# The residual stored early, the weighted rows added to it in memory by GpSimd's transfers

## What was changed

Once the residual is complete and the last expert weights have been issued, SyncE stores all eight tiles of `x_res` to the output. At the end VectorE makes only the products `s1 * y`. GpSimd, once that store has landed, issues six transfers that add `y` to the output in device memory, one for each group of `LAST`. SyncE issues no stores at the end and waits for the six transfers.

```diff
@@ SyncE, after the last expert weights are issued
+            o_v = out.rearrange("(t p) d -> p t d", p=P)
+            eng.wait_ge(sem("s_spr"), 4)
+            eng.dma_start(o_v, x_res[:, :, :]).then_inc(sem("s_base"), 16)
             for k in range(NBLK):
@@ SyncE, at the end
-            o_v = out.rearrange("(t p) d -> p t d", p=P)
-            for n, (t, w) in enumerate(LAST):
-                eng.wait_ge(sem("s_final"), n + 1)
-                eng.dma_start(o_v[:, t:t + w, :], routed[:, t:t + w, :]).then_inc(sem("s_out"), 16)
             eng.wait_ge(sem("s_out"), 16 * len(LAST))
@@ VectorE, result(n)
                 dve.wait_ge(sem("s_g1"), n + 1)
-                link(tt(y[:, v, :], s1[:, v, :], y[:, v, :], ALU.mult))
-                tt(routed[:, v, :], y[:, v, :], x_res[:, v, :], ALU.add).then_inc(sem("s_final"), 1)
+                tt(y[:, v, :], s1[:, v, :], y[:, v, :], ALU.mult).then_inc(sem("s_final"), 1)
@@ GpSimd, after its last indirect transfer
+            o_v = out.rearrange("(t p) d -> p t d", p=P)
+            pool.wait_ge(sem("s_base"), 16)
+            for n, (t, w) in enumerate(LAST):
+                pool.wait_ge(sem("s_final"), n + 1)
+                nc.gpsimd.dma_start(o_v[:, t:t + w, :], y[:, t:t + w, :], accum_op=ALU.add).then_inc(sem("s_out"), 16)
```

## What the kernel has to compute

```python
x = x + s * g                                   # layer 0: the residual that the change stores early
xn = _layernorm(x, axis=-1)
s = _L1_attn_ref(xn, ...)                       # recurrence, then layer norm
g = _silu(_L1_ffn_ref(xn, ...))                 # silu(routed expert + shared expert)
x = x + s * g                                   # the output
```

## Where the time went without the edit

| | before |
|---|---|
| median of three runs | 476.73 us |
| the profiled execution's own time | 478.27 us |
| its span in the profile | 476.1 us |
| TensorE matmul busy | 444.9 us (93%) |
| VectorE busy | 310.5 us (65%) |
| ScalarE busy | 263.1 us (55%) |
| GpSimd busy | 198.5 us (42%) |
| last matmul group ends | 468.67 us |
| last VectorE instruction ends | 473.68 us |

### Profiler output for the unedited kernel

One profiled execution on the slowest core, in us unless ns is written; L12 is line 12 of the kernel. 1 busy time (PEld: TensorE's weight loads), 2 busy tenths in 40 slices (PEclk: granted clock), 3 DMA queues, 4 the chain that ended last, 5 costly groups with the idle time before them and its releaser, 6 DMA issues.

```text
span 476.1 us, 8320 instructions
## 1 busy us (share of the span) xinstructions
PE 444.9 (93%) x2408; PEld 297.8 (63%) x2408; DVE 310.5 (65%) x1083; ACT 263.1 (55%) x673; POOL 198.5 (42%) x275
## 2 busy tenths in 40 slices
PE   3999998999999999999999999999899999999992
PEld 2766556766766666766666688744565566666661
DVE  6199677767767868899999625555564366223587
ACT  2544526676667676788878531077942276352122
POOL 2067447777786766711110001027601583132130
PEclk9999998999999999999999999999999999999999
DMA  8990270756845010010000049891110111110032
GB/s 276 216 286 3 46 209 15 108 81 83 116 76 81 23 45 3 1 45 2 2 0 1 3 149 389 296 380 55 58 33 13 33 44 46 57 34 12 23 110 89
DMA packets 35784, 42.15 MB, mean 89 GB/s; under 512 B 10176, under 2 KB 29760, under 8 KB 35232
## 3 DMA queue, kind: packets, MB, share of 16 engines
q1 hardware_dynamic: 34496, 38.58, 31.5%
q0 software_dynamic: 1104, 3.02, 1.8%
q10 hardware_dynamic: 144, 0.07, 0.1%
HBM read 27.22 MB, written 6.04 MB: 70 GB/s over the span
## 4 chain that ended last, share of the span: by engine, by line
PE 64%; DVE 14%; issue 6%; ACT 5%; DMA 4%; POOL 3%; SPq 2%; DVEq 0%; ACTq 0%
PE ps L1591 14%; PE ps L1605 8%; PE ps L1483 6%; PE ps L1266 5%; PE ps L226 4%; PE ps L233 4%; PE ps L1389 4%; PE ps L1338 3%; PE ps L225 3%; PE ps L1302 3%; SPq L401 2%; PE ps L1279 2%; DMA R<-R 2%; DVE EXP L255 2%; DVE R L246 2%
## 5 line engine op out<-in xcount | busy, mean ns | idle before, releaser
L269 POOL TENSOR_SCALAR MB<-MB,ri 128x128 f32<-128x128 f32 (+1 forms) x128 | 70.4, 562 | 34.1 <-DVE ri L261 33.6
L279 ACT ACTIVATE MB<-MB,mx 128x128 f32<-128x128 f32 (+1 forms) x128 | 57.1, 447 | 46.1 <-DVE mx L246 45.9
L246 DVE CUSTOM_DVE_ANT_0 MB<-ps,tables 128x128 f32<-128x128 f32 (+1 forms) x128 | 40.3, 353 | 25.4 <-PE ps L226 25.3
L1591 PE MATMUL ps<-EXP,rope_feat 128*128 x120 | 54.2, 594 | 0.2 <-issue 0.2
L279 ACT ACTIVATE R<-R,mx 128x128 f32<-128x128 f32 (+1 forms) x128 | 49.2, 446 | 9.3 <-DVE mx L246 9.1
L735 DVE TENSOR_TENSOR MB<-MB,ps 128x512 f32<-128x512 f32 x23 | 15.8, 685 | 56.6 <-ACT MB L1243 29.6
L1243 ACT ACTIVATE MB<-ps 128x512 f32<-128x512 f32 x23 | 13.7, 597 | 61.4 <-PE ps L1591 61.3
L255 DVE COPY EXP<-ps 128x384 f32<-128x384 f32 x80 | 43.7, 547 | 2.2 <-PE ps L233 2.2
L882 POOL TENSOR_TENSOR rstd<-ve,half_neg 128x2 f32<-128x2 f32 x12 | 9.2, 769 | 77.8 <-DVE ve L488 77.8
L246 DVE CUSTOM_DVE_ANT_0 R<-ps,tables 128x128 f32<-128x128 f32 (+1 forms) x128 | 39.3, 353 | 2.3 <-issue 1.2
L1591 PEld LDWEIGHTS ps<-EXP,rope_feat 128*128 128x128 f32 x120 | 22.5, 190 | 24.3 <-issue 23.9
(11 more groups left out here) (253 smaller groups left out, 1025.9 us busy)
## 6 DMA issues: line engine op xcount, KB each, us to landing
EXP<-in_w_gu SPq DMA_DIRECT2D x8, 1024.0 KB, 11.3
R<-R SPq DMA_DIRECT2D x64, 64.0 KB, 2.0
EXP<-in_w_dn SPq DMA_DIRECT2D x8, 512.0 KB, 11.8
EXP<-in_w_nope SPq DMA_DIRECT2D x1, 2048.0 KB, 10.5
EXP<-in_w_o SPq DMA_DIRECT2D x1, 2048.0 KB, 14.4
EXP<-xn SPq DMA_DIRECT2D x16, 128.0 KB, 4.6
EXP<-EXP SPq DMA_DIRECT2D x16, 128.0 KB, 4.8
MB<-sorted_rows SPq DMA_DIRECT2D x15, 128.5 KB, 2.0
```

The costliest lines, as they stand in the source:

```text
L246: last = nc.vector.tensor_tensor_reduce(out=c.scr[l % c.scr_depth][:, lo:hi], in0=ps[:, c.banks[l % c.depth], lo:hi], in1=mask[:, lo:hi], ...
L269: last = nc.gpsimd.tensor_scalar(v[:, lo:hi], v[:, lo:hi], ri[:, at, k + q:k + q + 1], 1.0, ALU.mult, ALU.mult)
L279: last = nc.scalar.activation(c.prob[l % c.prob_depth][:, lo:hi], c.scr[l % c.scr_depth][:, lo:hi], ACT.Exp, bias=c.least(l, q), scale=-1. ...
L1591: last = mm_(ps[:, bank, :], rows(k), weight(m, k * 2 * FF + w * FF, FF), start=(k == 0), stop=(k == 1))
```

## Forecast, written ahead of the run

VectorE bounded the end before, GpSimd's one-by-one transfers after: last issue 472.1 + 3 x 1.3 = 476.0 us, landing 478.5 us, perhaps 0.4 us later, plus 0.7 us, given as 479.4 us; forecast 479.8 us, range 477.3 to 482.8 us.

## Timing with the edit

The edit cost 0.76% of the run time.

The kernel after takes 480.59 us (median of nine runs, 479.57 to 481.19), the kernel before, beside it on the same chip, 476.57 us. The two medians are 4.0 us apart; the ratio over all runs is 1.0076, with a 95% interval of 1.0055 to 1.0096, so by the ratio the change costs about 3.6 us.

The account below looks back on a forecast made before the run.

Parts of the forecast that it names:

- The early store of the residual costs nothing.: Mid-kernel, at about 310.5 us behind the last expert weights: SyncE's residual store should be free, its next loads coming long after.
- Leaving out the sums takes 2.2 us from VectorE's part.: After the last matmul: without sums, VectorE's products end at about 471.5 us in place of 473.68 us, 2.2 us less.
- GpSimd needs 2.3 us for the transfer of two tiles and 1.3 us from one to the next of one tile, and is the bound.: At the end: two-tile transfer from 469.8 to 472.1 us, then 1.3 us between issues; last starts at 476.0 us.
- The last transfer lands 2.5 us after its issue began, perhaps 0.4 us later by the addition.: Last output transfer: issued at 476.0 us, lands at 478.5 us, perhaps 0.4 us later because output is read and added to.
- 0.7 us from the last landing to the end of the span.: Kernel's very end: 0.7 us after the last landing, giving a span end of 479.4 us, 3.3 us more than before.
- The strongest way to the other side: At the end: plain transfers keep GpSimd about 0.4 us, last issue 471.6 us, time about 475.3 us; chance of faster 0.10.

## Review

### Why the prediction was right in sign and size, and where its steps missed

The forecast was 479.8 us, slower; measured were 480.59 us and a ratio of 1.0076 (1.0055 to 1.0096).

The main cause, outright: GpSimd's transfers add to the output instead of overwriting it, and at the kernel's end nothing hides that. With the six transfers overwriting (plain), everything else the same, the time from the last matmul to the end fell from 10.70 to 7.51 us. Adding transfers load the 16 transfer engines 2.7 times as much (the time of their packets, added up and shared out over the engines, is 8.0 us against 3.0 us for the 1.05 MB of the output), and tiles of 128 KB in line land about 0.9 us apart; they also take GpSimd longer to issue (0.89 us a tile against 0.55 us). As far as two runs show it, the engines' load sets the end, with GpSimd's issuing 1.25 us behind it: adding only half of the columns, with the issuing unchanged, took 1.25 us off, while issuing that ended 2.2 us sooner, with four tiles in one transfer, took nothing off. Overwriting gets back all of the 3.19 us because it shortens both.

The whole change is three terms of that stretch: leaving out the sums -1.68 us (5.75 us against 7.43 us, with SyncE issuing plain stores of the products), GpSimd in place of SyncE +1.76 us (7.51 us), adding in place of overwriting +3.19 us (10.70 us). Together +3.27 us, against about 3.6 us by the ratio. These are tails of one profile each. By the ratios the three terms are -0.8, +1.2 and +3.2 us, and only the third is clear of noise: the kernels with plain transfers, from SyncE and from GpSimd, both have intervals that include the time before.

Step by step:

- *The early store of the residual costs nothing.* No run contradicts it. It was issued at 310.44 us, right behind the last weights, and the last matmul ended at 468.30 us, against 468.67 us before. The last matmul moved by up to 2.2 us between profiles, so a small cost is not ruled out by this alone.
- *Leaving out the sums takes 2.2 us from VectorE's part.* Too small for VectorE: its last product ended 2.46 us after the last matmul, the last sum of before 5.01 us after it, 2.55 us. And the time got less of it than that: with SyncE issuing plain stores of the products, only 1.68 us, since SyncE started an issue every 0.4 to 0.8 us and products come faster, so its last issue started 0.8 us after the last product.
- *GpSimd needs 2.3 us for the transfer of two tiles and 1.3 us from one to the next of one tile, and is the bound.* This step failed. The indirect transfers' 0.99 us and the pauses between them did not carry over. The second of the adding transfers, of two tiles, took 1.22 us to issue and the four of one tile 0.89 us each, with no pauses (plain ones 0.76 and 0.55 us). GpSimd got to the last issue at 473.65 us and ended it at 474.53 us, where the forecast had it starting at 476.0 us, 2.35 us later. Nor did GpSimd's issuing set the end, though it was close to it: with the last four tiles in one adding transfer it ended 2.2 us sooner, and the kernel took 481.03 us, no less.
- *The last transfer lands 2.5 us after its issue began, perhaps 0.4 us later by the addition.* This was the term mis-sized the other way: 4.0 us from when GpSimd got to it (473.65 us) to the landing (477.6 us), in place of 2.9 us. The trace counts 5.4 us, from when the issue was taken up at 472.2 us, but in the first 1.4 us of that GpSimd was still at the issues ahead. One adding transfer behind five plain ones landed 3.1 us after its issue began, a plain one 2.3 us; the remaining 0.9 us is the line of additions ahead of it in the transfer engines. The addition was taken for a small delay of one transfer, while it is a load on the engines that adds up over eight tiles.
- *0.7 us from the last landing to the end of the span.* It was 1.4 us. In the kernel before it was only 0.4 us: its last store took 2.0 us to land, and not the 1.7 us that was the median. In the waits of SyncE's queue at the end of the kernel after

```profile
SPq L63 <- DMA out<-y: 16.8, 1, 16.8
SPq L63 <- PEq L63: 1.3, 1, 1.3
```

  the last wait of the program is 1.3 us, in the kernel before 0.2 us:

```profile
SPq L63 <- DMA out<-R: 1.6, 1, 1.6
SPq L63 <- PEq L63: 0.2, 1, 0.2
```

  It is 1.3 us with GpSimd's plain transfers too, and 0.2 us with SyncE's plain stores of the products. So 1.1 of the 1.76 us that GpSimd's queue costs in the tail come behind the last landing. What is done in that time no run shows; the engine named beside the wait had long been idle.

The forecast's number owes much to luck. Its terms add up to 476.0 + 2.5 + 0.4 + 0.7 = 479.6 us, not to the 479.4 us that it gave, and 3.3 us on top of the 476.73 us before would be 480.0 us, not 479.8 us. And the sum met the measured span of 479.0 us because two errors cancelled: GpSimd was expected to get to the last issue 2.35 us too late (476.0 against 473.65 us), and from there to the end 1.75 us too little was counted (2.9 + 0.7 us against 4.0 + 1.4 us).

The strongest way to the other side said that a plain transfer would keep GpSimd only 0.4 us, and that the time would fall to about 475.3 us. For overwriting ones 0.4 us is near (0.55 us), but even GpSimd's plain transfers left the time at 477.59 us, beside 477.15 us before.

Two places of the Trainium skill bear on this. "DMA: Bandwidth & Descriptors", the section on the anatomy of one DMA on GpSimd's path, fits a transfer's time as about 2.0 us plus its bytes at 436 GB/s; an estimate by it is 2.3 us for 128 KB and 2.6 us for 256 KB. The plain transfers agree: they landed in 2.3 and 2.6 us. The adding ones, 3.1 us for 128 KB with nearly free engines and 4.4 us for the first of 256 KB, do not follow it. "Collectives: The Full Stack", Part 3, says of ReduceScatter, a collective that adds in the transfer engines, that it runs at half the rate of AllGather because both operands have to be read, and not because of the adding itself. The direction agrees; here, for a store within one core, the packets' time grew 2.7 times, and no run splits it into reads and adding.

### What to carry to other kernels

Adding in memory by a transfer is not a free sum. Here it traded 2.6 us of VectorE at the end for packets that took 2.7 times as long in the transfer engines as a store's, and lost 3.3 us of tail. Whether it pays where later work hides the transfers no run tried. Before moving a sum off an engine, ask what follows it: here the queue that issues the stores would already have kept a third of the gain. And where the tail of a kernel is the subject, measure from the last instruction that the change does not touch: in one profile per run that told effects of about 1 us apart, where the whole kernel varied by 2 us and more. A difference of 0.5 us between two single profiles, as with the four tiles in one transfer, would need repeats.

### What the runs showed of the hardware that was not expected

- The issue of an adding transfer takes GpSimd longer than a plain one of the same shape: 0.89 us against 0.55 us for 128 rows of 1 KB, 1.34 us against 0.82 us for the first of 256 rows. It does not depend on the bytes (4.81 us for five at 1 KB and at 512 B a row), and one of 512 rows took only 1.3 us.
- Half the bytes in as many adding pieces still took 70% of the packets' time (5.6 us against 8.0 us).
- GpSimd's plain transfers went as 352 packets, its adding ones and SyncE's plain ones as 1120, for the same 1.05 MB. The plain ones took 3.0 and 3.1 us all the same.
- Where GpSimd had issued the last transfers, the program's last wait was 1.1 to 1.3 us, in place of 0.2 us behind SyncE's.
